# Self attention on one core: both PSUM banks of a head's turned probabilities copied by one ScalarE instruction

**Trace summary.** The page is one execution under the profiler, slowest core; times in us unless marked ns, Lnnn a source line. Parts: engine busy times, 40 slices in busy tenths (PEclk is TensorE's granted clock), DMA queues, the critical chain, the costliest instruction groups (busy, mean ns, idle before and its releaser), DMA issues. The chain is left out here.

```text
span 2708.2 us, 45389 instructions
## 1 busy us (share of the span) xinstructions
PE 2485.3 (92%) x13712; PEld 1858.5 (69%) x13712; DVE 1555.7 (57%) x4076; ACT 1262.4 (47%) x2712; POOL 999.8 (37%) x1234
## 2 busy tenths in 40 slices
PE   7789999768999999999998699999699999999997
PEld 4367676456776767767675467776478888888886
DVE  3168787556666566666665377777455424442442
ACT  1155555248687777868777345454241111111110
POOL 0024444336666566665665224444301101110111
PEclk9889999979999999999999889999899999999999
DMA  9511221243232332323232212212232001100100
GB/s 274 147 64 57 79 76 57 76 132 93 77 86 73 95 98 62 106 67 93 71 93 79 67 56 69 97 66 85 73 115 78 20 31 50 51 19 32 50 35 16
DMA packets 129476, 207.43 MB, mean 77 GB/s; under 512 B 39902, under 2 KB 40671, under 8 KB 129263
## 3 DMA queue, kind: packets, MB, share of 16 engines
q1 hardware_dynamic: 119023, 171.36, 22.0%
q0 software_dynamic: 10240, 33.56, 3.3%
HBM read 115.87 MB, written 38.65 MB: 57 GB/s over the span
## 5 line engine op out<-in xcount | busy, mean ns | idle before, releaser
L1374 DVE CUSTOM_DVE_ANT_0 s_scores<-s_ps_score,s_mask_add 128x512 f32<-128x512 f32 x512 | 334.3, 687 | 276.6 <-PE s_ps_score L1443 273.0
L1258 POOL TENSOR_SCALAR s_probs<-s_probs,s_inv 128x512 f32<-128x512 f32 x512 | 348.4, 693 | 310.6 <-DVE s_inv L1381 309.2
L1301 ACT ACTIVATE s_probs<-s_scores,s_low_score 128x512 f32<-128x512 f32 x512 | 366.1, 717 | 83.0 <-DVE s_low_score L1374 64.2
L1623 ACT ACTIVATE m_hid<-m_ps_hid,m_b 128x512 f32<-128x512 f32 x128 | 88.3, 690 | 572.8 <-PE m_ps_hid L104 535.5
L1310 ACT COPY s_probs_t<-s_ps_turn 128x512 f32<-128x512 f32 x512 | 271.5, 581 | 138.6 <-PE s_ps_turn L1453 138.6
L798 POOL TENSOR_TENSOR x_probs<-x_probs,x_inv 128x308 f32<-128x308 f32 x256 | 194.7, 764 | 328.1 <-DVE x_inv L906 326.5
L1453 PEld LDWEIGHTS s_ps_turn<-ident,s_probs 128*128 128x128 f32 x2048 | 236.1, 143 | 109.2 <-issue 58.0
L1453 PE MATMUL s_ps_turn<-ident,s_probs 128*128 128x128 f32 x2048 | 275.7, 279 | 37.3 <-ACT s_probs_t L1310 37.3
L850 ACT ACTIVATE x_probs<-x_scores 128x308 f32<-128x308 f32 x256 | 118.0, 461 | 333.3 <-DVE x_scores L916 332.2
L1651 DVE CAST m_hh<-m_hid 128x512 fp32r<-128x512 f32 x128 | 54.3, 424 | 371.9 <-ACT m_hid L1623 371.9
L1595 POOL TENSOR_TENSOR m_res<-m_res,m_gated 128x512 f32<-128x512 f32 x32 | 41.4, 1295 | 486.0 <-DVE m_gated L1664 485.4
(11 more groups left out here) (165 smaller groups left out, 5356.1 us busy)
## 6 DMA issues: line engine op xcount, KB each, us to landing
s_stack<-s_high_part SPq DMA_DIRECT2D x512, 64.0 KB, 2.0
x_after_cross<-x_res POOLq DMA_DIRECT2D x64, 256.0 KB, 2.3
norm_x<-x_after_cross SPq DMA_DIRECT2D x16, 1024.0 KB, 8.0
s_stack<-s_with_cos SPq DMA_DIRECT2D x256, 64.0 KB, 2.0
p_w<-L_xcond_adaLN_W SPq DMA_DIRECT2D x9, 1024.0 KB, 14.5
norm_x<-x SPq DMA_DIRECT2D x8, 1024.0 KB, 5.4
x_res<-x SPq DMA_DIRECT2D x8, 1024.0 KB, 5.1
s_res<-x_after_cross SPq DMA_DIRECT2D x8, 1024.0 KB, 6.8
```

Of the source, the lines that this page charges most:

```text
L1258: pool.tensor_scalar(tile, tile, inv[:, n % PR:n % PR + 1], 0.0, ALU.mult, ALU.add).then_inc(probs_done.sem, 1)
L1301: act.activation(probs[:, n % PR, :], scores[:, n % 2, :], ACT.Exp, bias=low_score[:, n % PR:n % PR + 1], scale=-1.0, accum_out=sums[:, n ...
L1374: dve.tensor_tensor_reduce(scores[:, n % 2, :], score_ps[n % 2][:, :], mask_add[:, 2 * half + n % 2, :], 1.0, BIG, ALU.add, ALU.min, low_s ...
```

**Timings so far.**

| What | Value |
|---|---|
| Median of 3 runs | 2710.63 us (2708.88 to 2711.36) |
| Profiled execution: own time, span | 2709.89 us, 2708.2 us |
| Busy over the span: PE, DVE, ACT, POOL | 92%, 57%, 47%, 37% |
| Busy from 600 to 1500 us: PE, DVE, ACT, POOL | 844.47, 581.81, 695.63, 561.45 us of 900 |
| Transposes of the probabilities (L1453) start | first 597.5 us, last 1502.6 us |
| Mean granted TensorE clock | 0.96 of full speed |

**Computes.**

```python
q, k, v = ...                       # rotated q and k, per half of the sequence
s = jnp.einsum('bqhd,bkhd->bhqk', q, k) * scale
s = jnp.where(mask, s, jnp.finfo(s.dtype).min)
a = jax.nn.softmax(s, axis=-1)
self_out = jnp.einsum('bhqk,bkhd->bqhd', a, v).reshape(b, s, d) @ attn_out_W
x = x + g_msa * self_out
```

**Modification.** The two PSUM tensors of one bank each become one tensor of two banks. PE transposes all eight blocks and signals once, where it signalled after each four. ScalarE waits for that signal and copies 128x1024 in one instruction, where two copies of 128x512 had a wait each. The next transposes wait for that one copy, where the first four waited for the first bank's copy and the next four for the second's. Counts and waits that name these semaphores are halved to match. SBUF, the values and every other instruction stay the same.

```diff
-        turned, turned_out = count("turned", 2 * HS), count("turned_out", 2 * HS)
+        turned, turned_out = count("turned", HS), count("turned_out", HS)
...
-        dense, score_ps, turn_ps = [ps(f"dense{n}") for n in range(2)], [ps(f"score{n}") for n in range(2)], [ps(f"turn{n}") for n in range(2)]
+        dense, score_ps = [ps(f"dense{n}") for n in range(2)], [ps(f"score{n}") for n in range(2)]
+        turn_ps = ctx.enter_context(nc.psum_tensor("s_ps_turn", [P, 2, 512], F32))
...
             def head(b, s):
-                act.wait_ge(turned.sem, turned.at(b, 2 * s - PR + 2))
+                act.wait_ge(turned.sem, turned.at(b, s - PR // 2 + 1))
...
-                for i in range(2):
-                    act.wait_ge(turned.sem, turned.at(b, 2 * s + i + 1))
-                    act.copy(probs_t[:, r, 2 * i:2 * i + 2, :], turn_ps[i][:, :].rearrange("p (c n) -> p c n", c=2)).then_inc(turned_out.sem, 1)
+                act.wait_ge(turned.sem, turned.at(b, s + 1))
+                act.copy(probs_t[:, r, :, :], turn_ps[:, :, :].rearrange("p i (c n) -> p (i c) n", c=2)).then_inc(turned_out.sem, 1)
...
             def tail(b, s):
                 pe.wait_ge(probs_done.sem, probs_done.at(b, 2 * s + 2))
-                for i in range(2):
-                    pe.wait_ge(turned_out.sem, turned_out.at(b, 2 * s + i - 1))
-                    for ch in (2 * i, 2 * i + 1):
-                        for j in range(2):
-                            c0 = ch % 2 * (S // 2) + j * P
-                            last = pe.transpose(turn_ps[i][:, c0:c0 + P], probs[:, (2 * s + j) % PR, ch * P:(ch + 1) * P], k.ident[:, :])
-                    last.then_inc(turned.sem, 1)
+                pe.wait_ge(turned_out.sem, turned_out.at(b, s))
+                for ch in range(KC):
+                    for j in range(2):
+                        c0 = ch % 2 * (S // 2) + j * P
+                        last = pe.transpose(turn_ps[:, ch // 2, c0:c0 + P], probs[:, (2 * s + j) % PR, ch * P:(ch + 1) * P], k.ident[:, :])
+                last.then_inc(turned.sem, 1)
...
-                pe.wait_ge(turned_out.sem, turned_out.at(b, 2 * HG * (slot + 1)))
+                pe.wait_ge(turned_out.sem, turned_out.at(b, HG * (slot + 1)))
```

**After the run.** Run time stayed within half a per cent, up by 0.32%.

| | median | lowest to highest | runs |
|---|---|---|---|
| before | 2709.94 us | 2705.93 to 2711.36 | 10 |
| after | 2718.36 us | 2714.23 to 2722.08 | 10 |

The ratio is 1.0032, with a 95% interval of 1.0023 to 1.0042: the change made the kernel 8.4 us slower by the medians. The profiled execution of after took 2714.24 us (span 2712.6 us), the one of before 2709.89 us. After's is thus one of the two shortest of its ten runs (2714.23 us is the lowest), while before's lies at the median: what is read from the pair of traces is one execution of each.

What follows compares the result with a forecast made beforehand. PE was taken to set the pace in self attention, so only its waits count: 8 us of later copies and banks less about 1 us for shorter copies, +7 us, gave 2717.5 us, with a range of 2710 to 2727 us.

Steps and rivals of the forecast that it cites:

- TensorE sets the pace, so only its waits count: Self attention: PE is busy 844 of 900 us, ScalarE 696, so time changes only by what PE waits for.
- The one copy saves 0.05 us: ScalarE's copies: one double-size copy about 1.0 us against 1.05 for the pair, saving about 0.05 us in each of 256 steps.
- Each delay is 0.4 us: Lost overlap of the two banks: the first bank comes free, or the copy ends, about 0.4 us later.
- 41 waits, half of them counted, at 0.4 us: PE's waits for copies over the 905 us phase: 16 us in full, half counted as waits come in runs, 8 us.
- The way to the other side: Runs limited by ScalarE: copy saves 0.15 us in some six steps per sequence, 7 us back, 2704 us; over 0.2% faster, chance 0.1.

**Why the prediction was right, and which of its terms were off.**

**The main cause.** The kernel got 8.4 us slower (2709.94 to 2718.36 us) because two engines that had overlapped now take turns. Two PSUM banks under two signals let TensorE (PE) transpose into one while ScalarE read the other; one signal and one copy end that. Where nothing else covers it, at the end of the stage, a step went from 1.39 to 2.26 us at full clock in both kernels. The copy starts later (1.13 us after the first transpose, where it was 0.74) and gives the first bank back later (PE starts 1.04 us after the copy does, where it was 0.71). Shown apart, with two copies kept: waiting for all eight transposes ahead of the first copy gave 2714.89 us, and holding PE's next transposes until both banks were copied gave 2713.92 us, beside 2709.27 us for the kernel before; the two together gave 2726.08 us. With 147 of the 256 copies left long, and two copies put back around the steps in which PE waits, the steps had their old lengths again: 13.12 us for the four steps 14 to 17 of a middle sequence (the norm steps, in which TensorE transposes the next sequence's normed input and has little dense work), where before had 13.10 and the change 13.81. That kernel took 2712.55 us, which by time alone can't be told from before (ratio 1.0008, 0.9995 to 1.0021), nor from a small loss; its stage was 5.0 us longer in the trace, 2.7 of it in one step at a low clock.

**TensorE sets the pace, so only its waits count: held for the steps, but its clock counts too.** In 26 of the 32 steps of a middle sequence the distance from step to step is the same within 0.02 us, though every copy in them is a long one. The loss that belongs to waits is in the norm steps, in step 30, which has a product of probabilities and values (attend) behind its wait, and where the stage ends.

**The one copy saves 0.05 us: held for ScalarE's own time.** A long copy takes 1011 ns, a short one 581; from the copy's start to ScalarE's next instruction it is 0.89 us, where it was 0.94. The Trainium skill, ScalarE: Activation LUTs, section "What ACT_TABLE_LOAD costs", gives 186 ns and 0.833 ns per element for an ACTIVATE with immediate scale and bias, and an overlap of 93 ns for ACTIVATEs back to back. Taken over to these copies, that makes an estimate of 1132 ns for the pair and 1039 ns for the one copy, a saving of 93 ns. The slope agrees (430 ns for 512 more elements is 0.84 ns each); the saving in ScalarE's time is only half of that, and the measurement decides. On the way to TensorE the one instruction saved more: with the same late waits, TensorE's next transposes began 1.20 us after two copies and 1.04 us after the one in a norm step, and a middle sequence's four norm steps took 0.37 us less. By the medians it is 2718.36 us against 2726.08 us, but 5.7 us of the difference between the two traces lay in the last sequence, mostly by the clock: the kernel with one instruction had the full clock from 1450 to 1500 us, and the one with two copies fell to 0.50 in between.

**Each delay is 0.4 us: about right.** At the end of the stage, where nothing covers it, the late start of the copy cost 0.44 us and the late release of the banks 0.49 us in each step. In the norm steps of the change itself the late start is 0.39 us (0.74 to 1.13) and the late release 0.33 us (0.71 to 1.04).

**41 waits, half of them counted, at 0.4 us: the sum was right, the make-up was not.** The prediction counted 41 waits of TensorE for the copies, took 0.4 us for half of them, 8 us, less 1 us for the shorter copies, and forecast 2717.5 us; the medians differ by 8.4 us, and the stage by 8.9 us. Read from the steps, the sum is this. In each middle sequence the run of norm steps costs 0.71 us, not one delay of 0.4, which is about what both kinds of delay make together (0.39 and 0.33 us): the copy that ScalarE has to wait for, and the last late bank. Step 30, with the attend behind it, costs 0.10 us, not 0.4. Six times 0.81 is 4.9 us. The last three steps cost 0.87 us each, 2.6 us; the prediction had no term for them. And where ScalarE has other work between its copies the delays are nearly all hidden: four such steps of the last sequence took 1.48 + 3.00 + 2.37 + 4.63 = 11.48 us before and 2.34 + 2.59 + 2.32 + 4.33 = 11.58 us after. So 7.5 us are waits that can be pointed at. A count of waits told their order of size; that the forecast came within 1 us of the median is luck, since the errors of its terms, and those of the clock below, happened to cancel.

**What the prediction left out: the clock.** PE's granted clock falls to 0.50 (1.2 GHz) behind the long waits of the norm steps, before and after alike. In the sixth sequence, before and then after:

```profile
1225.00:1230.00 5.00, 2.67 (x19) 2.29 (x20) 4.05 (x11) 4.94 (x12) 2.23 (x4) 0.96 0.43 105
1230.00:1235.00 5.00, 4.55 (x17) 2.45 (x20) 2.36 (x9) 4.32 (x11) 2.73 (x4) 0.50 0.43 105
```

```profile
1225.00:1230.00 5.00, 2.22 (x12) 1.50 (x13) 4.26 (x13) 4.97 (x10) 2.43 (x4) 0.71 0.43 105
1230.00:1235.00 5.00, 5.00 (x28) 3.91 (x30) 2.27 (x9) 4.63 (x11) 2.50 (x4) 0.61 0.40 98
```

(Start and end, length, busy us of PE, PEld, DVE, ACT and POOL, then the granted clock.) Which work falls into the slow stretch shifts with the waits: step 18 got on average 0.47 us shorter with the change in the middle sequences, from 1.60 us shorter in this one to 0.35 us longer in another. Here more of the slow stretch lay on waits and transposes (eight took 1.97 us at the lower level where they took 1.22 before) and less on the dense matmuls behind; that this holds for the average is a reading and not shown. In the profiled pair the pieces beside the 7.5 us of waits come to +1.4 us: -2.8 us in step 18 of the six middle sequences, +1.8 us in two steps of the fifth, which the change ran at granted clocks of 0.85 and 0.76 and before at 1.00, +2.3 us in the first sequence, 1.4 of it in one step (0.73 against 1.00), and +0.1 us in the last. So the net is a small rest of larger pieces of both signs, and in another execution they can fall otherwise. Spans of the change's runs went from 2712.6 us at a mean clock of 0.959 to 2720.3 us at 0.955. The Trainium skill, TensorE: Matmul & The Clock Gate, section "What's actually happening", says that "the default state is throttled, and activity releases the throttle"; the order of events in the rows above agrees: low busy time of PE first, 1.2 GHz next, and back to full speed while it is busy (1.00 from 1240 us before, from 1235 after). Low busy time was not always followed by a fall: with the change PE was busy for 3.07 of the 5 us from 1465 us on, and the clock stayed at 1.00.

**The way to the other side didn't come.** The strongest rival was that the long copy saves 0.15 us in each step where ScalarE is the limit, with the late start hidden, which would have made the kernel 7 us faster. Beside two copies with the same late waits the one instruction saved 0.37 us in the four norm steps of a sequence, 0.21 of it in one of them and 0.05 to 0.06 in each of the others, but the late waits alone cost 1.08 us there. The late start was not hidden: it cost 0.61 us in these steps with nothing else changed.

**What to carry to other kernels.**

Before two instructions on two banks are merged, look at who works on the other bank in the meantime: the merge saved ScalarE 0.05 us, and the two late waits took 0.44 and 0.49 us of overlap with TensorE in each step that had nothing else to hide behind, 0.87 us net. A merge of this kind is free where the producer has other work between its turns (26 of 32 steps here), so put it there and keep a signal per bank where the waits are. To size it, go by the distance from step to step in the two kinds of stretch, in the steady state, in the runs of waits and in the last steps of the stage, and not by a count of waits times one delay.

**What the runs showed that I had not expected.**

Delays that are small one by one cost more together here. With two copies kept, the wait for all eight transposes ahead of the copies was +5.6 us alone, the wait for both banks ahead of the next transposes +4.6 us alone, and both together +16.8 us, by the medians; in the last sequence PE was busy for 3.04 of 5 us, then ran at 0.50 of its clock, and two steps took 2.2 and 1.7 us more than in the kernel with the one copy, whose steps are just a little shorter and which kept the full clock in the same steps. That the clock makes up the whole surplus is not shown: by the self-attention stage of the profiled executions the three are +8.3, +6.0 and +15.9 us, so there the surplus over the sum is 1.6 us and not 6.5.

One ScalarE copy can read two PSUM banks and pays little for the second: a 128x1024 copy took 1011 ns where a 128x512 copy took 581, so the second bank's 512 elements added 430 ns, 0.84 ns each.
